# Two attention layers on eight cores: the opening of the first attention reordered, with 23 extra matmuls around the input transposes

## The chip, the cores and the metric

The kernel runs as one program on the 8 cores of one Trainium2 chip, with no traffic between cores. The metric is the device time of the slowest core in microseconds (us), the median of several executions.

## The reference

Two transformer layers on an input of 2 x 512 x 512: attention with 32 heads of width 16, an octonion feed-forward net with ternary weights, causal attention with latent keys and values, and a low-rank mixture. The change touches the first attention alone:

```python
x = x + _layernorm(_L0_attn_ref(_layernorm(x, axis=-1), L0_attn_attn_qkvw, ...), axis=-1)
...
qkv = x @ attn_qkvw + attn_qkvb
qkv = qkv.reshape(B, S, 3, HEADS, hd)
...
scores = jnp.einsum('bhqd,bhkd->bhqk', q, k) * scale
probs = jax.nn.softmax(scores, axis=-1)
ctx = jnp.einsum('bhqk,bhkd->bhqd', probs, v)
```

## The kernel before, in words

Each core holds the 512 tokens of one batch and computes all of the first attention for them. The later stages (`middle`, `layer1`) are separate blocks behind barriers and are the same text before and after. Every fp32 product is made of three matmuls on a high and a low part of both operands (`three`, L165), so one projection of 512 x 512 x 128 is 4 chunks x 3 = 12 matmuls of 512 columns. The high part is written by ScalarE (ACT) from PSUM, the low part by VectorE (DVE) as the rest.

The order is written out by hand, engine by engine, and held by semaphores. In `heads_and_attention0`:

- **The opening.** SP loads the input, the query and key weights, three ternary weights, then the value weights (`raw[2]`, the row `x_res<-in_qkvw`, L339). DVE normalises four tiles of 128 tokens, PE transposes them (L549, 16 matmuls on `ident`), ACT and DVE split them. Weights are split too: the high part by ACT (`high_weights`, L761), the low part of the key and value weights by POOL (L377, L382), of the query weights by DVE (L729).
- **The projections.** `heads_half` (PE) makes heads' chunk m in the order query 0, key 0, query 1, key 1 and so on; four chunks stand ahead of the attention (`AHEAD = 4`), the others in the attention steps that `HEADS_IN` names: `{4: 4, 5: 5, 6: 6, 9: 7}`. `out(m)` on ACT (L771) and on DVE (L617) writes the high and low part of chunk m. The four value tiles (`values_half`) run in steps 0 to 3 (`VALUES_IN`), each also 12 matmuls; ACT copies them out (L778).
- **The stacks.** A head's operands are gathered into a stack by 3 DMAs of 64 KB (`load_head`, L190). After chunks 0 and 1 are out (`out_lo` of 2), SP issues the loads of heads 0 and 1, then of the next sets of four heads; ACT issues those of heads 2 and 3. One semaphore covers two heads.
- **The attention steps.** Step n (32 of them, four query blocks for each set of 4 heads, and a tail of 8) has 4 first scores (L483), their maxima on DVE (`maximum`, L682, two of two heads each), 7 steps later the second scores (L501) and exponents on ACT (L789), 8 steps later the context (L514). `beside(n)` puts projections behind the first scores of a step. On DVE the low part of a projected chunk stands between the two maxima of the step after it, and `ternary_step` (L653, L659) stands behind the maxima of steps 1 to 7.

```python
VALUES_IN = {t: t for t in range(NT)}
...
if n == 0:
    pe.wait_ge(out_lo, 7)
```

The second line is in `context`: bank 6, which the context writes, has to be free of chunk 6 first.

Of the kernel before, what the change touches and what calls it, by code (L numbers as in the profile page):

```python
# [17 lines left out]
ACT = mybir.ActivationFunctionType  # L18
# [3 lines left out]
P = 128  # L22
# [171 lines left out]
def heads_and_attention0(nc, st, sb, sems, psum, bank, a, ident, neghalf, xT_hi, xT_lo, x_res, wkv, qk, v0, ctx0,  # L194
# [55 lines left out]
    GROUPS = (slice(0, NT // 2), slice(NT // 2, NT))  # L250

    (small_in, bias_v_in, ident_ok, zeroed, stat, aggr, eps_added, rstd_ok, x_normed, turned, xT_hi_ok, xT_lo_ok,
     w_hi_ok, wq_lo_ok, wk_lo_ok, wv_lo_ok, qbias_ok, proj, out_hi, out_lo, v_done, v_rows_ok) = sems(
        st, "A_small_in A_bias_v_in A_ident A_zeroed A_stat A_aggr A_eps A_rstd A_normed A_turned A_xT_hi A_xT_lo A_w_hi "
            "A_wq_lo A_wk_lo A_wv_lo A_qbias A_proj A_out_hi A_out_lo A_v_done A_v_rows")
    x_in = sems(st, "A_x_in0 A_x_in1")
    w_in = sems(st, "A_wq_in A_wk_in A_wv_in")
    t_cleared, tern_in, summed, totalled, means_ok, down_ok, limits_ok, scales_ok, above_ok, minus_ok = sems(
# [33 lines left out]
    M_TURN_LAG, C_ROWS_LAG, C_TURN_LAG = NB, BEHIND + NB, BEHIND + 2 + NB  # L292

    HEAD_BANKS = (4, 5, 6, 7, 6, 7, 6, 7)
    HEADS_IN = {4: 4, 5: 5, 6: 6, 9: 7}
    AHEAD = 4
    VALUES_IN = {t: t for t in range(NT)}

    def v_bank(t):  # L300
        return bank[4 + t % 2]
# [8 lines left out]
    with nc.Block() as block:  # L310
        @block.sync
        def _(sp):
            def load(t, heads=range(G)):
                sp.wait_ge(ones_ok, FILLS[t])
                sp.wait_ge(out_lo, 2 * (t // 2 + 1))
                if t == SETS:
                    sp.wait_ge(rescored, NB * G)
                for h in heads:
                    load_head(sp, stack_of(t, h), qk, t * G + h, stack_in[t % SETS][h // 2])

            def maxima(t):
# [12 lines left out]
            sp.dma_start(up, a["upT"]).then_inc(tern_in, 16)  # L334
            sp.dma_start(down_main, a["downT"]).then_inc(tern_in, 16)
            sp.wait_ge(t_cleared, 3)
            for n in range(2):
                sp.dma_start(down_rem[n * DI:n * DI + REM], a["down_restT"][n]).then_inc(tern_in, 16)
            sp.dma_start(raw[2], w_v[:, :, 2 * D:3 * D]).then_inc(w_in[2], 16)  # L339
            sp.dma_start(v_bias[:, :], a["qkvb"][2 * D:3 * D].rearrange("(a n) -> a n", a=1)  # L340
                         .to_broadcast([P, D])).then_inc(bias_v_in, 16)
            sp.dma_start(signs[:, :, :], a["signs"]).then_inc(signs_in, 16)

            load(0, range(0, 2))
            load(1)
# [88 lines left out]

        @block.tensor
        def _(pe):
            def heads_half(m, half):
                n, cols = m % 2, slice(m // 2 * P, (m // 2 + 1) * P)
                if half == 0:
                    pe.wait_ge(wk_lo_ok if n else wq_lo_ok, m // 2 + 1)  # L440
                    if m == 4:
                        pe.wait_ge(out_lo, 3)
                    elif m == 5:
                        pe.wait_ge(mrow_ok, 1)
                    elif m == 6:
                        pe.wait_ge(out_lo, 5)
                    elif m == 7:
                        pe.wait_ge(mrow_ok, 2)
                chunks = range(half * KC // 2, (half + 1) * KC // 2)
                mm = three(pe, bank[HEAD_BANKS[m]], [(w_hi[n][:, c, cols], w_lo[n][:, c, cols], xT_hi[:, c, :], xT_lo[:, c, :])  # L450
                                                     for c in chunks], start=(half == 0), stop=(half == 1))
                if half == 1:
                    mm.then_inc(proj, 1)

            def values_half(t, half):
# [12 lines left out]

            def beside(n):
                for half in (0, 1):  # L470
                    if n in VALUES_IN:
                        values_half(VALUES_IN[n], half)
                    if n in HEADS_IN:
                        heads_half(HEADS_IN[n], half)

            def first_scores(n, h):
                t, q = divmod(n, NB)
# [8 lines left out]
            def second_scores(n, h):  # L486
                t, q = divmod(n, NB)
                if n == 0 and h == 0:
                    pe.wait_ge(v_rows_ok, NT)
                if q == 0 and h == 0:  # L490
                    pe.wait_ge(max_in, (t + 1) * 16 * G)
                if n >= ALONE:
# [11 lines left out]
            def context(n):  # L504
                t, q = divmod(n, NB)
                pe.wait_ge(exped, (n + 1) * G)
                if n == 0:
                    pe.wait_ge(out_lo, 7)
                if q == 0:
                    pe.wait_ge(v_ok, t + 1)  # L510
                    if t:
# [7 lines left out]
            def turn_maxima(t):  # L519
                pe.wait_ge(msplit_ok, t + 1)  # L520
                if t == 0:
                    pe.wait_ge(means_ok, 2)
                elif t < 3:
                    pe.wait_ge(out_lo, 4 + 2 * t)
                else:
                    pe.wait_ge(normed, t - 2)
                if t:
                    pe.wait_ge(mrow_ok, t)
# [5 lines left out]
            def turn_context(t):  # L534
# [5 lines left out]
                    mm = pe.transpose(bank[7][:, q * P:(q + 1) * P], cT[:, q * P:(q + 1) * P], ident[:, :])  # L540
                mm.then_inc(c_turned, 1)

            pe.wait_ge(ident_ok, 1)
            for t in range(QT):
                pe.wait_ge(x_normed, t + 1)
                if t >= 2:
                    pe.wait_ge(xT_lo_ok, t - 1)
                for c in range(KC):
                    mm = pe.transpose(bank[t % 2][:, c * P:(c + 1) * P], xn[:, t % 2, c * P:(c + 1) * P], ident[:, :])  # L549
                mm.then_inc(turned, 1)  # L550
            pe.wait_ge(xT_lo_ok, QT)
            for m in range(AHEAD):
                heads_half(m, 0)
                heads_half(m, 1)

            for n in STEPS:
                again, weigh = after(n, BEHIND), after(n, BEHIND + 1)
# [31 lines left out]
        def _(dve):  # L589
# [21 lines left out]
                                  xT_hi[:, :, t * P:(t + 1) * P].bitcast(F32), ALU.subtract).then_inc(xT_lo_ok, 1)  # L611

            def out(m):
                of_k, c = m % 2, m // 2
                dve.wait_ge(out_hi, m + 1)
                hi, lo = (2, 3) if of_k else (1, 0)
                dve.scalar_tensor_tensor(out=qk[:, lo, c, :], in0=bank[HEAD_BANKS[m]],  # L617
                                         scalar=bias[:, KC + c:KC + c + 1] if of_k else bias_q[:, c:c + 1],
                                         in1=qk[:, hi, c, :].bitcast(F32), op0=ALU.add,
                                         op1=ALU.subtract).then_inc(out_lo, 1)  # L620

# [134 lines left out]
        def _(act):  # L756
# [9 lines left out]
                               ACT.Copy).then_inc(xT_hi_ok, 1)  # L766

            def out(m):
                of_k, c = m % 2, m // 2
                act.wait_ge(proj, m + 1)  # L770
                act.activation(qk[:, 2 if of_k else 1, c, :], bank[HEAD_BANKS[m]], ACT.Identity,  # L771
                               bias=bias[:, KC + c:KC + c + 1] if of_k else bias_q[:, c:c + 1]).then_inc(out_hi, 1)

            def value_rows(t):
                act.wait_ge(v_done, t + 1)
# [36 lines left out]
            high_weights(1)  # L812
            act.wait_ge(qbias_ok, 1)
            out(0)
            out(1)
            act.wait_ge(ones_ok, 2)
            act.wait_ge(out_lo, 2)
            for h in (2, 3):
                load_head(act, stack_of(0, h), qk, h, stack_in[0][1])
            high_weights(2)  # L820
            out(2)
            out(3)
            for n in STEPS:
                again = after(n, BEHIND)
                m_turn = turn_after(n, M_TURN_LAG)
# [999 lines left out]
```

## Time and profile before

| | us |
|---|---|
| median of 3 runs (450.22 to 451.03) | 450.6 |
| the profiled execution | 451.46 |
| its span on the slowest core (core 2) | 449.6 |
| spans of the eight cores | 442.0 to 449.6 |

The profile is of core 2 in one execution. Its views are the page (busy shares), the spans of the cores, a timeline (each row: start, length, engine, line, operation, what is written and read, and in brackets the idle time ahead with what ended it), the DMA issues, and windows, which give busy time and TensorE's granted clock for a stretch.
### The profile page before, as it was taken

The numbers are of one execution on the slowest core, as the hardware profiler recorded it, in microseconds if no ns is written. First come the engines' busy times: TensorE is split into PE (matmuls) and PEld (weight loads), VectorE is DVE, ScalarE is ACT, GpSimd is POOL, SyncE is SP. The second block draws the span as 40 slices with busy tenths as digits, with TensorE's granted clock in tenths as the row PEclk, the third lists the DMA queues.
The fourth block names the chain that finished last, engine by engine and source line by source line (L and its number), as shares of the span: only waits on it lengthen the run. The fifth ranks groups of instructions, "written<-read, shape, count | busy, mean of one in ns | idle before, by whom it ended". The sixth has DMA issues, their size and how long they took to land. (4 is left out here: it accounts for less than half of the span.)

```text
span 449.6 us, 5393 instructions; the slowest of 8 cores (442.0 to 449.6 us)
## 1 busy us (share of the span) xinstructions
PE 385.4 (86%) x1859; PEld 275.0 (61%) x1859; DVE 266.0 (59%) x486; ACT 212.8 (47%) x368; POOL 174.1 (39%) x250
## 2 busy tenths in 40 slices
PE   1767999999999887799999999689799999996753
PEld 1555653333333227588888889467588888886542
DVE  4435898788888703544848443544666665676242
ACT  2521234677777683212223130684576667676200
POOL 3424045883554500101302100074275667874400
PEclk9996996999999898778888888778889999999968
DMA  7965230344311104100000020467113444430000
GB/s 206 321 101 104 41 72 3 56 73 72 61 28 40 59 1 152 60 0 0 1 0 0 2 93 1 186 225 226 56 31 158 187 188 187 160 122 0 2 0 23
DMA packets 13739, 37.09 MB, mean 82 GB/s; under 512 B 3036, under 2 KB 3180, under 8 KB 11408
## 3 DMA queue, kind: packets, MB, share of 16 engines
q1 hardware_dynamic: 13424, 36.35, 26.9%
q10 hardware_dynamic: 288, 0.39, 0.6%
q8 instruction: 15, 0.25, 0.2%
q14 instruction: 12, 0.10, 0.1%
HBM read 30.05 MB, written 0.26 MB: 67 GB/s over the span
## 5 line engine op out<-in xcount | busy, mean ns | idle before, releaser
L682 DVE TENSOR_REDUCE negmax<-psum 128x2 f32<-128x1024 f32 x64 | 75.6, 1218 | 20.1 <-PE psum L483 19.5
L925 POOL TENSOR_TENSOR rstdC<-vepsC,neghalf 128x1 f32<-128x1 f32 x16 | 8.8, 552 | 91.7 <-DVE vepsC L1109 91.7
L1387 POOL TENSOR_TENSOR wq_lo<-wq_raw,wq_hi 128x2048 fp32r<-128x2048 f32 x8 | 36.7, 4587 | 14.6 <-ACT wq_hi L1562 14.6
L1387 POOL TENSOR_TENSOR wo_lo<-wo_raw,wo_hi 128x2048 fp32r<-128x2048 f32 x7 | 32.2, 4605 | 25.7 <-ACT wo_hi L1590 25.7
L789 ACT ACTIVATE x_res<-psum 128x512 f32<-128x512 f32 (+1 forms) x56 | 34.0, 663 | 12.6 <-PE psum L501 11.9
L789 ACT ACTIVATE wkv_raw<-psum 128x512 f32<-128x512 f32 (+1 forms) x58 | 33.9, 635 | 10.4 <-PE psum L501 10.1
L1668 DVE TENSOR_TENSOR lat_lo<-psum,lat_hi 64x256 fp32r<-64x256 f32 (+1 forms) x32 | 17.5, 556 | 19.7 <-ACT lat_hi L1580 13.2
L999 PE MATMUL psum<-m_down,qk 128*128 128x512 f32 x96 | 27.4, 441 | 0.0
L1062 ACT ACTIVATE ternary<-psum,tern_scales 128x512 f32<-128x512 f32 (+1 forms) x12 | 7.7, 638 | 39.1 <-PE psum L985 39.1
L1668 DVE TENSOR_TENSOR l_pT_lo<-psum,l_pT_hi 128x512 fp32r<-128x512 f32 (+1 forms) x24 | 13.1, 596 | 21.2 <-ACT l_pT_hi L1602 21.2
L999 PEld LDWEIGHTS psum<-m_down,qk 128*128 128x128 f32 x96 | 20.3, 219 | 3.9
L1602 ACT ACTIVATE l_pT_hi<-psum 128x512 fp32r<-128x512 f32 (+1 forms) x24 | 11.1, 527 | 23.6 <-PE psum L1477 23.6
L985 PE MATMUL psum<-m_gate,tT_hi 128*128 128x512 f32 (+1 forms) x48 | 19.7, 411 | 0.0
L1596 ACT ACTIVATE psum<-psum,l_negmax 128x512 f32<-128x512 f32 (+3 forms) x32 | 15.9, 498 | 8.0 <-DVE l_negmax L1686 8.0
L985 PE MATMUL psum<-m_gate,tT_lo 128*128 128x512 f32 (+1 forms) x48 | 19.3, 403 | 0.0
L985 PE MATMUL psum<-m_up,tT_hi 128*128 128x512 f32 (+1 forms) x48 | 19.3, 402 | 0.0
L985 PE MATMUL psum<-m_up,tT_lo 128*128 128x512 f32 (+1 forms) x48 | 19.3, 402 | 0.0
L1694 DVE TENSOR_SCALAR x_res<-psum,l_rden 128x512 f32<-128x512 f32 (+3 forms) x32 | 17.6, 551 | 1.1
L501 PE MATMUL psum<-stack 50*128 50x512 f32 x40 | 15.8, 505 | 1.5 <-ACT wkv_raw L789 1.1
L501 PE MATMUL psum<-m_up 50*128 50x512 f32 x40 | 15.5, 466 | 1.0 <-ACT x_res L789 0.6
L405 POOL TENSOR_SCALAR m_down<-ternary 128x64 fp32r<-128x64 f32 x64 | 13.6, 253 | 6.2 <-PE psum L501 6.2
L1477 PE MATMUL psum<-ident,x_res 128*128 128x128 f32 x80 | 11.5, 297 | 4.9 <-DVE lat_lo L1668 3.4
(272 smaller groups left out, 1065.6 us busy)
## 6 DMA issues: line engine op xcount, KB each, us to landing
wq_raw<-in_wq SPq DMA_DIRECT2D x7, 1024.0 KB, 6.8
wo_raw<-in_wo SPq DMA_DIRECT2D x7, 1024.0 KB, 4.8
m_up<-qk SPq DMA_DIRECT2D x30, 64.0 KB, 2.3
stack<-qk SPq DMA_DIRECT2D x24, 64.0 KB, 2.3
v<-in_x SPq DMA_DIRECT2D x2, 512.0 KB, 5.6
ctx<-in_qkvw SPq DMA_DIRECT2D x1, 1024.0 KB, 9.8
wkv_raw<-in_qkvw SPq DMA_DIRECT2D x1, 1024.0 KB, 13.2
x_res<-in_qkvw SPq DMA_DIRECT2D x1, 1024.0 KB, 17.4
```

Source lines behind the costliest of these rows:

```text
L405: pool.tensor_scalar(dst, src, sign, 1.0, ALU.mult, ALU.mult).then_inc(built, 1)
L501: pe.matmul(bank[again_bank(n, h)], stack[rows, K_SIDE, q * P:(q + 1) * P], stack[rows, Q_SIDE, :], start=True, stop=True).then_inc(rescor ...
L682: dve.tensor_reduce(negmax[t % 2][:, q, 2 * pair:2 * pair + 2], psum[:, 2 * pair:2 * pair + 2, :], AX_X, ALU.max, negate=True).then_inc(ma ...
L789: act.activation(pT[n % 2][:, heads, :], psum[:, at:at + width, :], ACT.Exp).then_inc(exped, width)
L985: mm = pe.matmul(dst, s[:, c, :], mats[c], start=(n == 0), stop=(n == 2 * KC - 1))
L999: mm = pe.matmul(bank[1][:, :], s[:, n, :], m_down[:, n, :], start=(n == 0 and s is hT_hi), stop=(n == NHC - 1 and s is hT_lo))
L1387: pool.tensor_tensor(flat(lo), flat(raw), flat(hi).bitcast(F32), ALU.subtract).then_inc(sem, 1)
L1477: mm = pe.transpose(bank[bk][:, col:col + P], probs[:, PROB_AT[q] + t * P:PROB_AT[q] + (t + 1) * P], ident[:, :])
L1596: act.activation(bank[bk][:, at:at + (q + 1) * P], bank[bk][:, at:at + (q + 1) * P], ACT.Exp, bias=negmax[:, q:q + 1], accum_out=den[:, q: ...
L1602: act.activation(pT_hi[:, at:at + width], bank[bk][:, col:col + width], ACT.Copy).then_inc(pT_hi_ok, 1)
L1668: dve.tensor_tensor(dst, src, hi.bitcast(F32), ALU.subtract).then_inc(sem, 1)
L1694: dve.tensor_scalar(probs[:, PROB_AT[q]:PROB_AT[q] + (q + 1) * P], bank[bk][:, at:at + (q + 1) * P], rden[:, q:q + 1], None, ALU.mult).the ...
```

## The change

- PE: 10 matmuls on the first stack's ones (`keep_busy`) ahead of the transposes, 5 after the second transposed tile, 8 after the fourth. They write bank 7, which nothing reads before it is overwritten. `busy_done` is a new semaphore that the stack loads wait for.
- Value tile 0 moves from step 0 to ahead of the attention; tiles 1, 2, 3 move to steps 0, 1, 2. Chunks 4 to 7 move from steps 4, 5, 6, 9 to steps 3, 4, 5, 6, and their order becomes query 2, query 3, key 2, key 3, with other banks.
- ACT splits the value weights between `out(0)` and `out(1)`, where it was after its DMA issues. It issues the loads of heads 1 and 3, SP those of 0 and 2.
- The waits follow: `context(0)` waits for all 8 low parts (it waited for 7), the second scores for 6, sets of heads from the fifth on for 8.

```diff
-    HEAD_BANKS = (4, 5, 6, 7, 6, 7, 6, 7)
-    HEADS_IN = {4: 4, 5: 5, 6: 6, 9: 7}
+    Q, K = 0, 1
+    HEADS = ((Q, 0), (K, 0), (Q, 1), (K, 1), (Q, 2), (Q, 3), (K, 2), (K, 3))
+    HEAD_BANKS = (4, 5, 6, 7, 6, 4, 7, 6)
+    HEADS_IN = {3: 4, 4: 5, 5: 6, 6: 7}
     AHEAD = 4
-    VALUES_IN = {t: t for t in range(NT)}
+    VALUES_IN = {0: 1, 1: 2, 2: 3}
...
             def load(t, heads=range(G)):
                 sp.wait_ge(ones_ok, FILLS[t])
-                sp.wait_ge(out_lo, 2 * (t // 2 + 1))
+                if t == 0:
+                    sp.wait_ge(busy_done, 1)
+                sp.wait_ge(out_lo, 2 * (t // 2 + 1) if t < SETS else 8)
...
-            load(0, range(0, 2))
+            load(0, (0, 2))
...
                 if n == 0 and h == 0:
                     pe.wait_ge(v_rows_ok, NT)
+                    pe.wait_ge(out_lo, 6)
...
                 if n == 0:
-                    pe.wait_ge(out_lo, 7)
+                    pe.wait_ge(out_lo, 8)
...
+            def keep_busy(times):
+
+                for _ in range(times):
+                    mm = pe.matmul(bank[7], fresh[0][:, K_SIDE, 0:P], fresh[0][:, K_SIDE, :], start=True, stop=True)
+                return mm
+
+            pe.wait_ge(ones_ok, 1)
+            keep_busy(10)
             pe.wait_ge(ident_ok, 1)
...
                 mm.then_inc(turned, 1)
+                if t == 1:
+                    keep_busy(5)
+            keep_busy(8).then_inc(busy_done, 1)
             pe.wait_ge(xT_lo_ok, QT)
             for m in range(AHEAD):
-                heads_half(m, 0)
-                heads_half(m, 1)
+                project_heads(m, 0)
+                project_heads(m, 1)
+            project_values(0, 0)
+            project_values(0, 1)
...
             out(0)
+            high_weights(2)
             out(1)
             act.wait_ge(ones_ok, 2)
+            act.wait_ge(busy_done, 1)
             act.wait_ge(out_lo, 2)
-            for h in (2, 3):
-                load_head(act, stack_of(0, h), qk, h, stack_in[0][1])
-            high_weights(2)
+            for h in (1, 3):
+                load_head(act, stack_of(0, h), qk, h, stack_in[0][h // 2])
             out(2)
             out(3)
+            value_rows(0)
```

**The order on ACT around the stack loads.** In `m_down<-x_res` the value weights are split (`m_down` holds their high part); `qk<-psum` is the high part of a chunk. Before:

```order
L761 ACTIVATE wkv_lo<-wkv_raw 128x2048
L771 ACTIVATE qk<-psum,q_bias_scaled 128x512
L771 ACTIVATE qk<-psum,qkv_bias 128x512
L190 DMA stack<-qk 16x2x512 x6
L761 ACTIVATE m_down<-x_res 128x2048
L771 ACTIVATE qk<-psum,q_bias_scaled 128x512
L771 ACTIVATE qk<-psum,qkv_bias 128x512
L778 ACTIVATE v<-psum 128x512 x4
```

and in the changed kernel:

```order
L780 ACTIVATE wkv_lo<-wkv_raw 128x2048
L790 ACTIVATE qk<-psum,q_bias_scaled 128x512
L780 ACTIVATE m_down<-x_res 128x2048
L790 ACTIVATE qk<-psum,qkv_bias 128x512
L190 DMA stack<-qk 16x2x512 x6
L790 ACTIVATE qk<-psum,q_bias_scaled 128x512
L790 ACTIVATE qk<-psum,qkv_bias 128x512
L797 ACTIVATE v<-psum 128x512 x4
```

The split of the value weights now stands ahead of the high part of chunk 1 and of the six DMAs.

**The order on DVE in steps 4 and 5.** `negmax<-psum` is a pair of maxima, `qk<-psum` the low part of a chunk, `ternary<-ternary` a pass over ternary weights. Before:

```order
L682 TENSOR_REDUCE negmax<-psum 128x2 x2
L653 TENSOR_SCALAR ternary<-ternary,limits 128x1360
L682 TENSOR_REDUCE negmax<-psum 128x2
L617 SCALAR_TENSOR_TENSOR qk<-psum,q_bias_scaled,qk 128x512
L682 TENSOR_REDUCE negmax<-psum 128x2
L659 SCALAR_TENSOR_TENSOR ternary<-ternary,limits 128x1360
L682 TENSOR_REDUCE negmax<-psum 128x2
L617 SCALAR_TENSOR_TENSOR qk<-psum,qkv_bias,qk 128x512
```

and now:

```order
L701 TENSOR_REDUCE negmax<-psum 128x2
L636 SCALAR_TENSOR_TENSOR qk<-psum,q_bias_scaled,qk 128x512
L701 TENSOR_REDUCE negmax<-psum 128x2
L672 TENSOR_SCALAR ternary<-ternary,limits 128x1360
L701 TENSOR_REDUCE negmax<-psum 128x2
L636 SCALAR_TENSOR_TENSOR qk<-psum,q_bias_scaled,qk 128x512
L701 TENSOR_REDUCE negmax<-psum 128x2
L678 SCALAR_TENSOR_TENSOR ternary<-ternary,limits 128x1360
```

Low parts stand in steps 4 to 7, where they stood in steps 5 to 7 and 10. DVE therefore does one more of them ahead of the first context.

**The order on PE at its start.** `psum<-stack` of 128x512 are the extra matmuls, `psum<-ident` the transposes, which stood in one run of 16:

```order
L552 MATMUL psum<-stack 128x512 x10
L563 MATMUL psum<-ident,ternary 128x128 x8
L552 MATMUL psum<-stack 128x512 x5
L563 MATMUL psum<-ident,ternary 128x128 x8
L552 MATMUL psum<-stack 128x512 x8
```

## Rows read from the trace of the kernel before

**Rows 1.** The page: span, then busy time and share of each engine.

```profile
span 449.6 us, 5393 instructions; the slowest of 8 cores (442.0 to 449.6 us)
...
PE 385.4 (86%) x1859; PEld 275.0 (61%) x1859; DVE 266.0 (59%) x486; ACT 212.8 (47%) x368; POOL 174.1 (39%) x250
```

**Rows 2.** Timeline of core 2, 0 to 26 us: start, length, what [idle before].

```profile
2.13 1.45 POOL L182 MEMSET stack<- 128x512 f32 x3
...
7.12 0.46 SPq L339 DMA_DIRECT2D x_res<-in_qkvw  x1
...
8.82 1.94 PE L549 MATMUL psum<-ident,ternary 128*128 128x128 f32 x8 [8.82 <-DVE ternary L605]
...
12.22 2.17 PE L549 MATMUL psum<-ident,ternary 128*128 128x128 f32 x8 [1.46 <-DVE ternary L605]
...
16.49 0.77 PE L165 MATMUL psum<-xT_hi,wkv_hi 128*128 128x512 f32 x1 [2.10 <-DVE m_down L729]
...
19.19 0.63 PE L165 MATMUL psum<-xT_hi,wkv_hi 128*128 128x512 f32 x1
...
19.61 0.63 PE L165 MATMUL psum<-xT_lo,wkv_hi 128*128 128x512 f32 x1
...
22.18 0.40 PE L165 MATMUL psum<-xT_hi,wkv_lo 128*128 128x512 f32 x1
...
22.41 0.39 PE L165 MATMUL psum<-xT_lo,wkv_lo 128*128 128x512 f32 x1
...
24.46 0.69 ACT L771 ACTIVATE qk<-psum,qkv_bias 128x512 fp32r<-128x512 f32 x1 [2.03 <-PE psum L165]
```

**Rows 3.** DMA issues, whole span: queue, count, size of one, us to landing.

```profile
x_res<-in_qkvw SPq DMA_DIRECT2D x1, 1024.0 KB, 17.4
```

**Rows 4.** Timeline of core 2, 26 to 48 us, columns as in rows 2.

```profile
26.02 5.18 ACTq L190 DMA_DIRECT2D stack<-qk  x6
...
31.25 1.91 ACT L761 ACTIVATE m_down<-x_res 128x2048 fp32r<-128x2048 f32 x1 [6.10 <-issue]
...
33.24 4.51 POOL L382 TENSOR_TENSOR m_gate<-x_res,m_down 128x2048 fp32r<-128x2048 f32 x1 [8.26 <-ACT m_down L761]
...
34.97 1.22 PE L483 MATMUL psum<-stack 48*128 48x512 f32 x4 [4.97 <-DMA stack<-qk]
...
37.81 0.80 PE L165 MATMUL psum<-m_down,xT_hi 128*128 128x512 f32 x1 [1.61 <-POOL m_gate L382]
...
42.64 0.73 PE L483 MATMUL psum<-stack 48*128 48x512 f32 x4
```

**Rows 5.** Windows of core 2, with TensorE's granted clock as PEclk.

```profile
core 2: us, PE busy (x) PEld busy (x) DVE busy (x) ACT busy (x) POOL busy (x), PEclk, DMA share, GB/s
...
34.80:41.60 6.80, 5.01 (x13) 3.56 (x14) 3.82 (x5) 0.00 (x0) 3.88 (x3) 0.50 0.54 99
...
68.90:75.80 6.90, 6.56 (x28) 1.90 (x28) 5.76 (x8) 2.85 (x6) 4.26 (x10) 0.51 0.01 3
...
200.00:225.00 25.00, 25.00 (x123) 21.84 (x122) 17.32 (x35) 7.35 (x13) 5.26 (x7) 0.81 0.00 1
```

**Rows 6.** Timeline of core 2, 48 to 72 us, columns as in rows 2.

```profile
50.52 2.36 DVE L682 TENSOR_REDUCE negmax<-psum 128x2 f32<-128x1024 f32 x2 [0.39 <-PE psum L483]
...
68.39 0.74 DVE L617 SCALAR_TENSOR_TENSOR qk<-psum,q_bias_scaled,qk 128x512 fp32r<-128x512 f32 x1
...
69.24 1.93 PE L514 MATMUL psum<-wkv_raw,ternary 128*32 128x512 f32 x8 [0.88 <-ACT x_res L789]
```

**Rows 7.** Timeline of core 2, PE alone, 74 to 90 us: the contexts.

```profile
74.34 1.74 PE L514 MATMUL psum<-x_res,ternary 128*32 128x512 f32 x8
...
80.31 1.06 PE L514 MATMUL psum<-wkv_raw,ternary 128*32 128x512 f32 x8
...
83.40 1.06 PE L514 MATMUL psum<-x_res,ternary 128*32 128x512 f32 x8
```

More of the change, by code:

```diff
@@ L252, in heads_and_attention0 @@
     (small_in, bias_v_in, ident_ok, zeroed, stat, aggr, eps_added, rstd_ok, x_normed, turned, xT_hi_ok, xT_lo_ok,
-     w_hi_ok, wq_lo_ok, wk_lo_ok, wv_lo_ok, qbias_ok, proj, out_hi, out_lo, v_done, v_rows_ok) = sems(
+     w_hi_ok, wq_lo_ok, wk_lo_ok, wv_lo_ok, qbias_ok, proj, out_hi, out_lo, v_done, v_rows_ok, busy_done) = sems(
         st, "A_small_in A_bias_v_in A_ident A_zeroed A_stat A_aggr A_eps A_rstd A_normed A_turned A_xT_hi A_xT_lo A_w_hi "
-            "A_wq_lo A_wk_lo A_wv_lo A_qbias A_proj A_out_hi A_out_lo A_v_done A_v_rows")
+            "A_wq_lo A_wk_lo A_wv_lo A_qbias A_proj A_out_hi A_out_lo A_v_done A_v_rows A_busy_done")
     x_in = sems(st, "A_x_in0 A_x_in1")
@@ L436, in _, with project_heads @@
         def _(pe):
-            def heads_half(m, half):
-                n, cols = m % 2, slice(m // 2 * P, (m // 2 + 1) * P)
+            def project_heads(m, half):
+                n, chunk = HEADS[m]
+                cols = slice(chunk * P, (chunk + 1) * P)
                 if half == 0:
-                    pe.wait_ge(wk_lo_ok if n else wq_lo_ok, m // 2 + 1)
+                    pe.wait_ge(wk_lo_ok if n == K else wq_lo_ok, chunk + 1)
                     if m == 4:
@@ L443, in heads_half @@
                     elif m == 5:
+                        pe.wait_ge(v_rows_ok, 3)
+                    elif m == 6:
                         pe.wait_ge(mrow_ok, 1)
-                    elif m == 6:
+                    elif m == 7:
                         pe.wait_ge(out_lo, 5)
-                    elif m == 7:
-                        pe.wait_ge(mrow_ok, 2)
                 chunks = range(half * KC // 2, (half + 1) * KC // 2)
@@ L453, in heads_half, with project_values @@
                     mm.then_inc(proj, 1)
-            def values_half(t, half):
+            def project_values(t, half):
                 toks = slice(t * P, (t + 1) * P)
@@ L471, in beside @@
                     if n in VALUES_IN:
-                        values_half(VALUES_IN[n], half)
+                        project_values(VALUES_IN[n], half)
                     if n in HEADS_IN:
-                        heads_half(HEADS_IN[n], half)
+                        project_heads(HEADS_IN[n], half)
             def first_scores(n, h):
@@ L522, in turn_maxima @@
                     pe.wait_ge(means_ok, 2)
-                elif t < 3:
-                    pe.wait_ge(out_lo, 4 + 2 * t)
-                else:
+                elif t == 1:
+                    pe.wait_ge(out_lo, 7)
+                elif t >= 3:
                     pe.wait_ge(normed, t - 2)
@@ L613, in out @@
             def out(m):
-                of_k, c = m % 2, m // 2
+                which, c = HEADS[m]
                 dve.wait_ge(out_hi, m + 1)
-                hi, lo = (2, 3) if of_k else (1, 0)
+                hi, lo = (2, 3) if which == K else (1, 0)
                 dve.scalar_tensor_tensor(out=qk[:, lo, c, :], in0=bank[HEAD_BANKS[m]],
-                                         scalar=bias[:, KC + c:KC + c + 1] if of_k else bias_q[:, c:c + 1],
+                                         scalar=bias[:, KC + c:KC + c + 1] if which == K else bias_q[:, c:c + 1],
                                          in1=qk[:, hi, c, :].bitcast(F32), op0=ALU.add,
@@ L768, in out @@
             def out(m):
-                of_k, c = m % 2, m // 2
+                which, c = HEADS[m]
                 act.wait_ge(proj, m + 1)
-                act.activation(qk[:, 2 if of_k else 1, c, :], bank[HEAD_BANKS[m]], ACT.Identity,
-                               bias=bias[:, KC + c:KC + c + 1] if of_k else bias_q[:, c:c + 1]).then_inc(out_hi, 1)
+                act.activation(qk[:, 2 if which == K else 1, c, :], bank[HEAD_BANKS[m]], ACT.Identity,
+                               bias=bias[:, KC + c:KC + c + 1] if which == K else bias_q[:, c:c + 1]).then_inc(out_hi, 1)
             def value_rows(t):
```

## The prediction

> **What bounds the kernel now.** The page comes first: PE is busy for 86% of the 449.6 us span, and the cores' spans run from 442.0 to 449.6 us with the same program [rows 1]. So the whole is PE's, but a busy share says nothing of the opening, where this change lies, and some us come and go with where a core's clock falls.
>
> Then the timeline of core 2, the slowest. The reader should see three things in it. (a) In the opening PE starts projecting at 16.49 us. Its matmuls start 0.42 us apart (19.19, 19.61), later 0.23 us apart (22.18, 22.41) [rows 2]. The clock rises between: 0.42 us is the pace at 1.2 GHz, 0.23 at 2.4. (b) PE ends its four chunks at about 30.0 us and stands 4.97 us, until 34.97, when the last stacks land, 8.95 us after the issues began at 26.02 [rows 4]. It stands again until 37.81 us for the low value weights. POOL makes those in 4.51 us from 33.24, after 8.26 us idle, because ACT split the weights only at 31.25, behind its six DMA issues [rows 4]. (c) In this pause the clock falls: it is 0.50 from 34.8 to 41.6 us [rows 5]. From the start of value tile 0 at 37.81 to step 1's scores at 42.64 it takes 4.8 us [rows 4]; at the 0.23 us pace the 12 matmuls take 2.8.
>
> In steps 3 to 7, DVE is the one that ends last. Its maxima of step 3 start at 50.52, the low part that frees the context's bank ends at 68.39 + 0.74 = 69.13, and the first context starts at 69.24 [rows 6]. From there each context starts 3.09 us after the last one (80.31 to 83.40), except that chunk 7 lies in step 9: 74.34 to 80.31 is 5.97 us [rows 7].
>
> **The change, part by part.**
>
> *The 23 extra matmuls.* At the 0.42 us pace ten take 4.2 us. The first of three ones memsets (2.13, 1.45 us for three) is done at about 2.6 us, so the ten end near 6.9, ahead of the transposes at 8.82: no cost. The next five stand behind the second tile, from 10.8 for 2.1 us, and run up to 0.7 us into the transposes of 12.22 [rows 2]. The last eight hold the first projection until at most 16.49 + 2.1 = 18.6. Against it, if the clock is up by 16.5, the slow matmuls up to 21 save 11 x 0.19 = 2.1 us. I cost both ends at nothing, because ACT covers them: chunk 1 is not wanted before 26.4 (next part). From 18.6, with the clock up after three matmuls, chunks 0 and 1 need 3 x 0.42 + 21 x 0.23 = 6.1 us, until 24.7. Without that cover the cost would be 2.1. Chunks 2 and 3 end by 30.3 and are covered by the low value weights, due at 31.0.
>
> *The split of the value weights ahead of chunk 1.* They land 17.4 us after their issue at 7.12, so at 24.5 us [rows 2, 3]. ACT takes 1.91 us for the split [rows 4], until 26.4. Only then come chunk 1's high part (0.69 us, at 24.46 before) [rows 2] and its low part on DVE (0.74, by [rows 6]). With the hand-overs the loads start at about 28.0 us instead of 26.02: 2.0 us lost, and the last stack lands at 37.0 instead of 34.97. POOL starts on the low value weights at 26.5, 6.7 us sooner, and has them at 31.0.
>
> *Heads 1 and 3 on ACT, 0 and 2 on SP.* The first pair of heads lands after three issues on each queue, about 3 us sooner; but step 0 ends with its second pair, and that one still waits for the twelfth load. One issue takes 5.18 / 6 = 0.86 us on either queue [rows 4], as before. Nothing. The new wait on `busy_done` ends by 18.6 and is covered by 9 us.
>
> *Value tile 0 ahead of the attention.* It runs from 31.0 to 33.8 at the fast pace or 36.1 at the slow one, both ahead of the last stack at 37.0: hidden. Step 0 then starts its tile, now tile 1, at 37.0 plus 0.7 for the scores, 37.7, as before at 37.81. What is left of this part is the clock. If it is up, step 1 comes at 40.8 instead of 42.64: 1.8 us gained. If it is down as long as before: 0. The pause of 4.97 us is now cut by 12 matmuls into two of 2 to 3 us, so I take about five fewer matmuls at the slow pace, 5 x 0.19 = 1.0 us, and keep 0 and 1.8 as ends.
>
> *One low part more ahead of the first context.* DVE needs 18.6 us from 50.52 to 69.13 [rows 6]; with 0.74 us more it is 19.35. Step 3 1.0 us sooner gives 49.5 + 19.35 = 68.9: 0.25 us is left of the 1.0. With 0 gained before, 0.75 is lost; with 1.8, 1.05 is left. At best DVE takes it up in its idle time and all 1.8 stay.
>
> *Chunk 7 out of step 9.* 5.97 - 3.09 = 2.88 us, of which 1.74 - 1.06 = 0.68 is the context at the slow clock (the context took 1.74 us there, 1.06 in the next two steps) [rows 7]. Gain 2.2. Least: 0.8, if ACT's exponents had used that time to catch up. Most: 2.9. The 12 matmuls now in step 6 instead of value or key work there change nothing, since steps 3 to 6 each held 12 before too.
>
> *Waits for `out_lo` of 6 and 8.* The second scores of step 7 need low part 6, done in step 5; the fifth set's loads need 8, done in step 7, and SP is at them in step 8. Nothing. POOL's later work is earlier, and nobody waits for it.
>
> *The sum.* 0.25 + 2.2 = 2.45 us less. The profiled execution took 451.46 us (the 449.6 span and 1.9 around it), which becomes 449.0. The median of 450.6 lies 0.86 below the profiled run, so the forecast is 448.1. What follows the attention moves along unchanged.
>
> A rule speaks against denser matmuls. After the attention the granted clock is 0.81 (200 to 225 us), where PE is busy for 25.00 of 25.00 us [rows 5]; in the opening it is 0.50 or 1.00. If 0.81 were to come on in steps 0 to 6 as PE's pause is filled, their 7 x 12 matmuls would take 0.23 / 0.81 = 0.284 instead of 0.23 us. That is 84 x 0.054 = 4.5 us more, 452.6 in all. The Trainium skill, TensorE: Matmul & The Clock Gate, "Seeing it yourself", says that 13/16 of the clock is granted once three cores of a die run dense matmuls; by that rule the sum would be the 452.6, by the rows it is 448.1.
>
> **The rivals.**
>
> *The clock is down in step 0 as long as before.* For: PE still stands from about 34.3 to 37.0 for the last stack. Against: it stood 4.97 us before. Then -0.75 + 2.2 = 1.45 less: 449.1, still faster.
>
> *The clock is up in step 0 and the second slow stretch goes too.* From 68.9 to 75.8 it is 0.51 [rows 5], and the contexts in it are 74.34 - 69.24 = 5.10 us apart against 3.09 [rows 6, 7]. 1.05 + 2.2 + 2.0 = 5.25 less: 445.3. Against: the steps before it are as dense as they were.
>
> *No change, by that second stretch.* With no projection in step 9, the clock may take one more step to rise: 2.0 us back, 449.1 + 2.0 = 451.1 with the clock down in step 0, 450.1 with the forecast. It decides if the clock is still 0.50 when step 9's context is over.
>
> *Slower, by the clock staying down from the pause through steps 1 and 2.* Each of these then costs 4.8 - 2.8 = 2.0 us more: 449.1 + 4.0 = 453.1. It decides if the clock is not back by step 1's tile. For: in the changed kernel PE works in shorter pieces there. Against: 3.8 us of dense matmuls brought it back at 41.6.
>
> *Slower, by 0.81 in the attention:* 452.6, above. Against: steps 1 to 6 are dense before too, and the page shows the full clock there.
>
> *The change doesn't do what it says:* the extra matmuls leave the clock at 1.2 GHz in the opening. By the covers above the end doesn't move for it.
>
> **How the numbers follow.** A measurement of this kernel tells about 0.2%, 0.9 us, from no change: faster is under 449.7, slower over 451.5. Forecast 0.43, clock down as before 0.19, both stretches better 0.08, no change 0.17, slower by the clock down 0.10, by 0.81 0.03. Faster 0.70, same 0.17, slower 0.13. The range from 446.0 to 451.2 holds the forecast with its bounds (447.3 with the clock up, 449.5 with the least for chunk 7), the next case and the no-change case; it leaves out the ends.
>
> **What would show it.** Right: the stack loads begin near 28.0 us on core 2, later than 26.0; the value weights' split starts at 24.5 and POOL's low part ends near 31; the matmuls reach 0.23 us before 21 us, with no gain at the loads; step 0's tile begins near 37.7; DVE's low part ends last before the first context, which starts between 68 and 70; the next contexts but one are 3.1 to 3.8 us apart where 5.97 stood. Wrong: loads that start before 26 us, a granted clock of 0.50 through step 1 or beyond 76 us, 0.81 before 150 us, or a context interval over 5 us at step 9.

## The result, and the profile after

The changed kernel takes 446.87 us (median of 8 runs) beside 450.7 us for the kernel before (8 runs): ratio 0.989, 95% interval 0.9864 to 0.9917, so 5.0 us less by the ratio (3.7 to 6.1) and 3.8 by the medians. The two differ in part because some executions of any of these kernels are disturbed on one die, and the ratios and intervals leave those out (for e7 and e10 below too few are left for a ratio) while the medians keep them. Run again as a control the changed kernel gave 0.9884 (0.9849 to 0.9919). The direction was forecast, the size not: 448.1 was predicted, a gain of 2.5 us, which lies outside the interval.

The page after, slowest core (core 4): the span, then TensorE (PE) busy.

```profile
span 443.1 us, 5439 instructions; the slowest of 8 cores (428.9 to 443.1 us)
...
PE 387.8 (88%) x1882; PEld 277.0 (63%) x1882; DVE 264.7 (60%) x486; ACT 212.7 (48%) x368; POOL 174.2 (39%) x250
```

PE is busy 2.4 us longer than in [rows 1], with the span 6.5 us shorter. This profiled run is the changed kernel's fastest (444.95 us), the one before lay above its median, so 6.5 is too much. After the last context of the first attention the slowest core needed 282.4 us before (core 2, 167.16 to 449.6) and 282.7 now (core 4, 160.39 to 443.1), so in this pair of profiles the whole difference lies ahead of that point, where the change is. Of the eight cores all ran at 0.81 from 200 to 225 us before and only two do now, but the slowest core is one of these both times, so this is not where its time comes from.

The timeline of core 4 after, PE, 0 to 52 us: start, length, what [idle before].

```profile
2.71 4.63 PE L552 MATMUL psum<-stack 128*128 128x512 f32 x10 [2.71 <-POOL stack L182]
...
9.80 1.39 PE L552 MATMUL psum<-stack 128*128 128x512 f32 x5
...
13.85 2.09 PE L552 MATMUL psum<-stack 128*128 128x512 f32 x8
16.20 0.47 PE L165 MATMUL psum<-xT_hi,wkv_hi 128*128 128x512 f32 x1 [0.26 <-DVE m_down L748]
16.50 0.40 PE L165 MATMUL psum<-xT_lo,wkv_hi 128*128 128x512 f32 x1
...
27.79 0.40 PE L165 MATMUL psum<-xT_hi,m_down 128*128 128x512 f32 x1
31.50 0.52 PE L165 MATMUL psum<-m_down,xT_hi 128*128 128x512 f32 x1 [3.31 <-POOL m_gate L386]
...
35.71 0.40 PE L165 MATMUL psum<-m_down,xT_lo 128*128 128x512 f32 x1
36.04 0.73 PE L488 MATMUL psum<-stack 48*128 48x512 f32 x4
36.70 0.50 PE L165 MATMUL psum<-m_down,xT_hi 128*128 128x512 f32 x1
...
39.81 0.73 PE L488 MATMUL psum<-stack 48*128 48x512 f32 x4
```

Read it against [rows 2, 4]. The extra matmuls end at 15.9 and the projection starts at 16.20, 0.23 to 0.3 us apart from the first. PE then stands from 28.2 to 31.50 for the low value weights, and the scores at 36.04 show no wait: they follow value tile 0 directly, the stacks are there by then. Step 1 starts at 39.81, where the slowest core before had 42.64. The same core before had 43.36.

ScalarE (ACT) and GpSimd (POOL) of the same core, 24 to 32 us.

```profile
24.91 1.92 ACT L780 ACTIVATE m_down<-x_res 128x2048 fp32r<-128x2048 f32 x1 [4.89 <-DMA x_res<-in_qkvw]
26.73 0.67 ACT L790 ACTIVATE qk<-psum,qkv_bias 128x512 fp32r<-128x512 f32 x1
28.30 3.95 ACTq L190 DMA_DIRECT2D stack<-qk  x6
...
26.91 4.54 POOL L386 TENSOR_TENSOR m_gate<-x_res,m_down 128x2048 fp32r<-128x2048 f32 x1 [1.79 <-ACT m_down L780]
```

ACT waits for the value weights as forecast, but its six issues take 3.95 us, not the 5.18 of [rows 4]: 0.66 us each instead of 0.86.

VectorE (DVE) and the contexts of core 4, from step 3's maxima on.

```profile
47.69 2.36 DVE L701 TENSOR_REDUCE negmax<-psum 128x2 f32<-128x1024 f32 x2 [0.39 <-PE psum L488]
...
65.70 0.74 DVE L636 SCALAR_TENSOR_TENSOR qk<-psum,qkv_bias,qk 128x512 fp32r<-128x512 f32 x1
...
66.54 1.93 PE L520 MATMUL psum<-wkv_raw,ternary 128*32 128x512 f32 x8 [0.87 <-ACT x_res L808]
...
71.65 1.61 PE L520 MATMUL psum<-x_res,ternary 128*32 128x512 f32 x8
...
75.28 1.06 PE L520 MATMUL psum<-wkv_raw,ternary 128*32 128x512 f32 x8
...
78.38 1.06 PE L520 MATMUL psum<-x_res,ternary 128*32 128x512 f32 x8
```

From the maxima to the first context it takes 18.85 us, against 18.72 in [rows 6]: the additional low part costs next to nothing. Before, DVE stood for 0.20 us at 58.15 and 0.38 us at 67.25, both times for scores of PE; now it stands once, for 0.18 us, so idle time took up more than half of the 0.74 us. The interval over step 9 is 3.63 us (71.65 to 75.28), where [rows 7] had 5.97.

Windows of core 4, with the granted clock as PEclk.

```profile
29.80:31.80 2.00, 0.30 (x1) 0.30 (x2) 1.34 (x1) 0.00 (x0) 2.00 (x2) 1.00 0.85 184
31.80:35.30 3.50, 3.50 (x10) 2.69 (x9) 2.29 (x4) 1.27 (x2) 0.57 (x2) 0.51 0.69 158
36.00:39.80 3.80, 3.80 (x19) 2.85 (x18) 2.36 (x2) 0.60 (x1) 0.00 (x0) 1.00 0.57 103
66.00:72.80 6.80, 6.26 (x28) 1.89 (x28) 5.88 (x8) 3.02 (x6) 6.80 (x16) 0.50 0.00 0
```

The clock falls behind the pause as before, but now value tile 0 takes the slow matmuls (31.8 to 35.3), and step 0 from 36.0 on runs at 1.00. The second slow stretch, 6.8 us long, begins just ahead of the first context, as in [rows 5], and so 2.9 us sooner. On core 3 it is 24 us long, a window of that core:

```profile
63.50:87.40 23.90, 23.21 (x86) 7.85 (x87) 14.75 (x18) 11.85 (x22) 19.83 (x63) 0.50 0.18 34
```

### The profile page after: what moved, and what is told of

Its sections match the earlier page's. It is cut to its first block and busy times, and to the rows that moved or that the text cites. A ratio compares the mean times of both kernels' runs of the same rounds, so it can differ in the third digit from the quotient of the medians.

```text
span 443.1 us, 5439 instructions; the slowest of 8 cores (428.9 to 443.1 us)
## 1 busy us (share of the span) xinstructions
PE 387.8 (88%) x1882; PEld 277.0 (63%) x1882; DVE 264.7 (60%) x486; ACT 212.7 (48%) x368; POOL 174.2 (39%) x250
## 5 line engine op out<-in xcount | busy, mean ns | idle before, releaser
L1408 POOL TENSOR_TENSOR wo_lo<-wo_raw,wo_hi 128x2048 fp32r<-128x2048 f32 x7 | 32.2, 4606 | 25.7 <-ACT wo_hi L1611 25.7
L1020 PE MATMUL psum<-m_down,qk 128*128 128x512 f32 x96 | 27.4, 441 | 0.0
L507 PEld LDWEIGHTS psum<-stack 50*128 50x128 f32 x40 | 6.8, 195 | 15.8 <-ACT wkv_raw L808 8.0
```

The costliest lines, as they stand in the source:

```text
L507: pe.matmul(bank[again_bank(n, h)], stack[rows, K_SIDE, q * P:(q + 1) * P], stack[rows, Q_SIDE, :], start=True, stop=True).then_inc(rescor ...
L1020: mm = pe.matmul(bank[1][:, :], s[:, n, :], m_down[:, n, :], start=(n == 0 and s is hT_hi), stop=(n == NHC - 1 and s is hT_lo))
L1408: pool.tensor_tensor(flat(lo), flat(raw), flat(hi).bitcast(F32), ALU.subtract).then_inc(sem, 1)
```

## The experiments

The table sets them side by side. The middle columns are medians over the eight cores of the profiled execution: when ACT's loads start, when step 1's scores start, when the first context starts, when the last context starts. The column us is the median of all executions.

| kernel | loads | step 1 | first context | last context | us | ratio to before |
|---|---|---|---|---|---|---|
| before | 25.8 | 42.4 | 69.0 | 165.0 | 450.7 | 1 |
| changed | 27.5 | 39.0 | 65.7 | 160.9 | 446.87 | 0.989 (0.9864 to 0.9917) |
| e1, no extra matmuls | 27.6 | 37.9 | 64.6 | 159.8 | 445.18 | 0.9893 (0.9815 to 0.9972) |
| e2, before, heads swapped | 25.3 | 40.9 | 67.5 | 162.5 | 451.45 | 0.9978 (0.9954 to 1.0002) |
| e3, heads not swapped | 27.5 | 40.9 | 67.6 | 161.1 | 448.56 | 0.9901 (0.9863 to 0.994) |
| e4, value tile 0 in step 0 | 27.5 | 42.8 | 69.6 | 163.4 | 451.69 | 0.9997 (0.9981 to 1.0014) |
| e5, chunk 7 in step 9 | 27.9 | 39.9 | 64.4 | 162.4 | 449.08 | 0.9935 (0.9914 to 0.9957) |
| e6, before, early split | 27.6 | 42.3 | 68.8 | 166.5 | 452.29 | 1.0012 (0.9982 to 1.0042) |
| e7, chunk 1 ahead of the split | 24.2 | 38.9 | 65.6 | 160.2 | 448.51 | none |
| e8, pause filled | 27.6 | 37.9 | 64.6 | 158.9 | 444.37 | 0.976 (0.9687 to 0.9833) |
| e15, the same again | 27.7 | 37.9 | 64.6 | 158.8 | 445.44 | 0.9884 (0.9843 to 0.9925) |
| e9, pause and steps 7, 8 filled | 27.7 | 37.9 | 64.9 | 157.7 | 444.69 | 0.9859 (0.983 to 0.9888) |
| e14, only steps 7, 8 filled | 27.5 | 39.2 | 66.3 | 157.9 | 444.73 | 0.9858 (0.9825 to 0.9891) |
| e13, as e9, no extra matmuls | 27.4 | 39.0 | 66.0 | 158.7 | 444.91 | 0.985 (0.9819 to 0.9882) |
| e11, as e8, no extra matmuls | 27.5 | 39.2 | 65.9 | 161.1 | 445.52 | 0.9874 (0.9847 to 0.9902) |
| e10, before, pause filled | 25.7 | 40.6 | 67.2 | 163.6 | 450.76 | none |
| e12, changed, control | 27.6 | 39.0 | 65.8 | 161.0 | 446.63 | 0.9884 (0.9849 to 0.9919) |

The kernel before took 451.41, 451.98, 450.78 and 451.41 us beside e1 to e4, e5 to e8, e9 to e12 and e13 to e15.

**e1_no_extra** leaves out the 23 unread matmuls and the waits for `busy_done`.

```diff
-            keep_busy(10)
...
-                    keep_busy(5)
-            keep_busy(8).then_inc(busy_done, 1)
```

> The changed kernel without the 23 extra matmuls. My theory (they are covered): the stack loads still start near 28.3 us and the time stays within 1 us of the changed kernel, since in its trace chunk 1's high part waits until 26.73 for the split of the value weights. Rival (the warm start is worth it): the first tile and the projection run at the 0.42 us pace, PE ends its four chunks near 30 instead of 28 us, value tile 0 follows without a pause, and the clock is another one in step 0: then the time is 1 to 2 us longer, because step 0's tile falls into a stretch at 0.50, or shorter if the clock never falls.

0.9893, with a wide interval: no loss is seen. The clock rises at 18 to 23 us instead of 6 to 12, and yet step 1 is 1.1 us sooner. The chunks end later, so PE's pause is shorter (2.32 us on core 3 of e1, 3.31 on core 4 above), and the clock falls behind it on one core of eight, where it falls on seven with the 23.

**e2_before_interleaved** is the kernel before with the changed kernel's heads for each queue, **e3_after_paired** the changed one with those of before.

```diff
-            load(0, range(0, 2))
+            load(0, (0, 2))
...
-            for h in (2, 3):
-                load_head(act, stack_of(0, h), qk, h, stack_in[0][1])
+            for h in (1, 3):
+                load_head(act, stack_of(0, h), qk, h, stack_in[0][h // 2])
```

> The kernel before, with the loads of heads 1 and 3 on ACT and 0 and 2 on SP, nothing else changed. Prediction on record: no effect, issues stay 0.86 us apart (5.18 us for six). Theory formed from the changed kernel's trace, where six took 3.95 us: with the two queues writing different halves of the stack's rows an issue takes 0.66 us, the last stack lands 1 to 1.5 us sooner, ACT reaches the value weights' split 1.2 us sooner, and the kernel is about 1.2 us faster. Rival: the 3.95 us come from a quieter DMA at the later start; then the six still take 5.2 us here.

> The changed kernel with the loads as before (heads 0 and 1 on SP, 2 and 3 on ACT). By the theory of the two halves, ACT's six issues take 5.2 us again, the last stack lands near 37.5 instead of 36.0 us and the time is 1 to 1.5 us longer. By the rival of the quieter DMA, 3.95 us and the same time.

This is the step called "nothing", and it isn't. ACT's six issues take 3.90 to 3.94 us in e2 and 4.97 to 5.18 in e3, on every core. Step 0's scores of e3, core 5, loads begun at 27.44:

```profile
36.41 0.74 PE L488 MATMUL psum<-stack 48*128 48x512 f32 x4 [1.37 <-DMA stack<-qk]
```

They wait for the last stack 8.97 us after the first issue, the 8.95 of [rows 4]. In e2, core 0, with loads begun at 26.91, the two pairs come apart:

```profile
31.43 0.50 PE L483 MATMUL psum<-stack 48*128 48x512 f32 x2 [0.58 <-DMA stack<-qk]
...
33.76 0.50 PE L483 MATMUL psum<-stack 48*128 48x512 f32 x2 [1.82 <-DMA stack<-qk]
```

The last is there after 6.85 us, 2.1 us sooner. Without the swap the changed kernel's step 1 is 1.9 us later: step 0's scores start at 36.4 instead of 35.1 (medians), and from there to step 1 it takes 4.5 us instead of 3.8, as the clock is still down in step 0 on some cores. In the whole time e3's ratio lies 0.001 above the changed kernel's, well inside the intervals, so the swap's share of the end is not settled. In the kernel before the swap brings step 1 1.5 us forward, of which 0.5 is there when the loads begin, and the total 1.0 us (-0.1 to 2.1).

**e4_tile0_in_step0** moves value tile 0 out of the pause.

```diff
-            project_values(0, 0)
-            project_values(0, 1)
...
+                if n == 0:
+                    project_values(0, 0)
+                    project_values(0, 1)
```

> The changed kernel with value tile 0 moved from ahead of the attention into step 0, ahead of tile 1: PE's pause from 28 to 36 us is empty again. My theory: the clock falls in the pause, step 0 holds 24 matmuls, step 1's scores start 2.8 us later for the tile and up to 2 us more for the clock: 3 to 4.8 us slower than the changed kernel. Rival: the filled pause is worth only the tile's 2.8 us at most, since DVE sets the time of the first context: 1.5 to 2.8 us slower.

The gain is gone: step 1 comes 3.9 us later, and the total is at 0.9997, though the last context still starts 1.6 us sooner than before. So the gain hangs on 12 matmuls lying in a pause that was there anyway. The rest of the change makes that pause usable and moves chunk 7 into the slot that comes free, which is why this price and that of chunk 7 below are not to be added.

**e5_chunk7_in_step9** puts chunk 7 back, with bank 7 and waits that fit (the first context waits for 7 low parts again).

```diff
-    HEADS_IN = {3: 4, 4: 5, 5: 6, 6: 7}
+    HEADS_IN = {3: 4, 4: 5, 5: 6, 9: 7}
```

> The changed kernel with chunk 7 back in step 9 and bank 7, as before. Theory: moving it out was worth what the slot costs, so the interval between the second and third context goes back from 3.1 to about 5.3 us on a core whose clock is up (5.3 to 6.0 before, 3.1 after), the attention ends 2.1 us later (2.25 less the 0.16 us by which the low part delays the first context), and the ratio to the kernel before goes from 0.989 to about 0.994. Rival (the least of the prediction, 0.8 us): the exponents catch up in that time, a later interval shrinks below 3.1 us, and the ratio stays near 0.991. Rival (the opening, not chunk 7, gives all): ratio 0.989.

0.9935, so 0.0045 or 2.0 us of the gain gone, as the first theory said; the two intervals just touch (0.9914 and 0.9917). The way differs: with step 6 free the first context comes 1.2 us sooner than in the changed kernel, though its step 1 is 0.9 us later. The interval at step 9 is then 5.8 to 6.8 us on the eight cores, not the 5.3 expected, and takes back more than that.

**e6_before_split_early** moves the split of the value weights alone.

```diff
             out(0)
+            high_weights(2)
             out(1)
```

> The kernel before with only the split of the value weights moved ahead of chunk 1's high part. Theory: the stack loads start about 2 us later (near 28 instead of 26), POOL has the low value weights by 31 instead of 37.8, and step 0's value tile then waits for the last stack alone, which lands near 37: its start stays within 0.5 us of before, as does step 1's, and the ratio is 0.998 to 1.002. Rival: the pause on TensorE grows by the 2 us, the clock is down for longer, and the kernel is 1 to 2 us slower (ratio 1.002 to 1.005).

1.0012: no difference. The loads start 1.8 us later and step 1 comes where it was. Alone this edit trades one wait for the other; in the changed kernel it makes room for value tile 0, which needs the low value weights.

**e7_out1_first** takes chunk 1's high part ahead of that split.

```diff
             out(0)
-            high_weights(2)
             out(1)
+            high_weights(2)
```

> The changed kernel with chunk 1's high part ahead of the split of the value weights on ScalarE, so that the loads don't wait for the split. Chunk 1's matmuls end at 22.2 us by the trace, so SyncE's loads start near 24 us instead of 28.3; ScalarE's six issues lie behind the split still, at 26.8 instead of 28.3. Theory A: what ends step 0's wait is now value tile 0 at the slow clock (31.5 to 35.9 us), not the loads; step 0 doesn't start sooner, ratio 0.989 as the changed kernel. Theory B (the prediction's: the 2.0 us of later loads are lost): step 0 and all behind it come 1.5 us sooner, ratio 0.986.

The loads begin 3.3 us sooner and step 1 0.1 us sooner: theory A as far as step 1; for the total there is no ratio. So the 2.0 us by which the change delays the loads are not on the path to step 1; value tile 0 at the slow clock is. On cores 5 and 7, where the clock stayed up behind the pause, step 1 starts at 37.3 and 36.9 us, on the six others at 38.4 to 39.6.

**e8_fill_pause** and **e15_fill_pause_again** fill PE's pause.

```diff
+            for _ in range(13):
+                pe.matmul(bank[0], xT_hi[:, 0, 0:P], xT_hi[:, 0, :], start=True, stop=True)
             project_values(0, 0)
```

> The changed kernel with 13 more matmuls with an unread result (0.23 us each, 3.0 us) between chunk 3 and value tile 0, in TensorE's pause from 27.9 to 31.5 us; nothing waits for them. Theory: the clock then doesn't fall at 30 to 32 us, value tile 0 ends near 34.3 instead of 35.9, and step 1's scores come at the loads' start plus 10.1 us (38.3 where 39.8 stood), so 1 to 1.5 us sooner, ratio 0.986, unless the stretch at the slow clock from 63 us takes it back. Rival: the clock falls for another reason than the pause and is 0.50 from 30 us all the same; ratio 0.989. Rival (denser matmuls are punished): the clock stands at 0.81 or 0.50 for longer afterwards, ratio over 0.990.

> The changed kernel with only the pause filled, once more on this chip. Theory: step 1's scores near 37.8 us on all cores, 1.2 us sooner than the changed kernel's 39.0; the ratio is 0.983 to 0.987, and the 0.976 of the first time was an interval from few executions. Rival: 0.976 again, so that filling the pause is worth 5 us and more than the clock in step 0.

The clock does not fall at 30 us on any core, and step 1 is 1.1 us sooner both times. The first ratio, 0.976, rests on two executions and did not hold: the second is 0.9884, which is the changed kernel's, where 0.983 to 0.987 was expected. A sooner step 1 is not seen at the end.

**e9_fill_steps** fills the pause as e8 does and adds eight small matmuls in steps 7 and 8, **e14_steps_only** has those eight alone, **e13_steps_pause_no_extra** has both fillings but not the 23.

```diff
+                if n == BEHIND:
+                    pe.wait_ge(out_lo, 7)
+                if n in (BEHIND, BEHIND + 1):
+                    for _ in range(4):
+                        pe.matmul(bank[7][:, 0:P], ident[:, :], ident[:, :], start=True, stop=True)
```

> The changed kernel with the 13 matmuls in the pause (as in the last of the runs before) and eight more small ones with an unread result where TensorE stands for the exponents in steps 7 and 8. Theory: the stretch at 0.50 that starts at 63 to 70 us on most cores begins in those two gaps; with them filled it is gone on more cores, each such core gains 1.3 to 2 us, and the ratio is 0.972 to 0.976 where it was 0.976. Rival: the gaps are short of what matters (the light steps 9 to 11 bring the fall), the clock falls in the same places, and the ratio stays 0.976. Rival: the eight matmuls delay the first context by over 0.5 us.

> The changed kernel with only the gaps of steps 7 and 8 filled; the pause stays. Theory: the clock falls at 30 us as in the changed kernel (step 1's scores at 38.5 to 40 us) but not at 63 to 70 us; the attention ends 1.5 to 2 us sooner than the changed kernel's 160 us on the cores that had two slow records there, and the ratio is 0.985 to 0.987. If that stretch costs the slowest core nothing (rival), the ratio stays 0.989.

> The changed kernel without its 23 matmuls in the opening, with the pause (13 matmuls) and the gaps of steps 7 and 8 filled. Theory: the 23 are worth nothing for the time, the loads start as before at 27 to 28 us, and the ratio is within 0.003 of that with all three (0.986). Rival: without them the last chunks end at 29 to 30 us, the 13 push value tile 0 by 1 us or more, and the ratio is 0.989 or above. No core's clock falls between 60 and 90 us by either.

A window of core 0 in e9, 60 to 90 us:

```profile
60.00:90.00 30.00, 28.44 (x169) 12.23 (x168) 26.17 (x30) 21.50 (x41) 26.16 (x77) 1.00 0.29 53
```

and its contexts in the timeline:

```profile
65.33 1.07 PE L520 MATMUL psum<-wkv_raw,ternary 128*32 128x512 f32 x8
68.43 1.06 PE L520 MATMUL psum<-x_res,ternary 128*32 128x512 f32 x8
71.52 1.06 PE L520 MATMUL psum<-wkv_raw,ternary 128*32 128x512 f32 x8
```

In all three kernels the slow stretch from 63 to 88 us is gone on all eight cores; contexts are 3.10 us apart from the first. The attention ends 2.2 to 3.2 us sooner than in the changed kernel, and the ratio is 0.985 to 0.986 three times, against 0.9884 and 0.989: 1.1 to 1.8 us, with intervals that overlap. So a gain is likely and not shown, and the 0.972 to 0.976 expected of e9 was missed. The rival of a first context more than 0.5 us later falls: its distance from step 1 goes from 26.7 to 27.1 us. A part of what the attention gains is lost behind it: the slowest core of e9 and of e13 needs 285.6 and 285.5 us after its last context, where the changed kernel's needs 282.7. Why is open.

**e11_fill_no_extra** is e8 without the 23.

> The changed kernel without its 23 matmuls in the opening but with the 13 in the pause. Theory: the 23 are worth nothing, since the split of the value weights covers chunk 1 with or without them; with the 13 the chunks end about 1 us later than with both, the fillers end near 31.5 to 32 and value tile 0 up to 1 us later, so the ratio is 0.976 to 0.979, against 0.976 with both. Rival (the clock up since 6 to 8 us is what pays): ratio over 0.984.

0.9874 beside 0.9884 for e15. With the pause filled the 23 bring step 1 1.1 to 1.3 us forward (e15 against e11, e9 against e13); with the pause open they push it back by 1.1 (the changed kernel against e1). In the total neither shows, and the 0.976 to 0.979 expected of e11 was missed with e8's first ratio.

**e10_before_filled** fills the pause of the kernel before, moving no work.

```diff
+            for _ in range(20):
+                pe.matmul(bank[0], xT_hi[:, 0, 0:P], xT_hi[:, 0, :], start=True, stop=True)
...
+                    for _ in range(8):
+                        pe.matmul(v_bank(0), xT_hi[:, 0, 0:P], xT_hi[:, 0, :], start=True, stop=True)
```

> The kernel before with 20 unread matmuls (4.6 us) after chunk 3 and 8 more (1.9 us) between step 0's scores and its value tile, so that its pause from 30 to 37.8 us is filled but no work is moved. Theory: the clock stays up, the value tile takes 2.8 us from 37.8, step 1's scores come near 40.8 instead of 42.6, and the ratio is 0.995 to 0.996: what the clock alone is worth. What is left of the changed kernel's gain (0.989) is then the value tile in the pause and chunk 7. Rival (the clock falls anyway, by time and not by the pause): ratio 1.000. Rival (fillers end late and delay the tile): slower, 1.002.

Step 1 comes 1.9 us sooner, as the clock's price says, but the total is 450.76 beside 450.78, where 0.995 to 0.996 was expected. The second slow stretch is gone on five of the eight cores; on the slowest (448.8 us) it came at 67.9 to 74.7 us all the same. What the clock alone is worth at the end stays open.

**e12_after_again** is the control.

> The changed kernel itself, once more, as a control on the same chip as the three others: ratio 0.987 to 0.991, TensorE's clock 0.50 from 30 to 36 us on most cores, value tile 0 at the slow pace, and step 1's scores 11.2 to 11.6 us after the loads start.

It repeats the changed kernel in every column, within 0.3 us.

## Why the prediction was right in direction and wrong in size

- **The 23 matmuls, priced at nothing.** No price is seen in the total (e1, e11, e13). The reason was incomplete: they end the chunks sooner, lengthen the pause and so bring the clock down for value tile 0.
- **The split ahead of chunk 1, 2.0 us lost.** The loads did start at 28.04 us on core 2, but e7 shows that this costs nothing at step 1, as the tile behind the low value weights ended later than the stacks.
- **The heads' swap, "Nothing".** This is the step that failed. The prediction took 0.86 us for an issue on either queue "as before"; measured is 0.66. The last stack lands 6.9 us after the first issue, not 8.95, and step 0's tile starts near 36 us instead of 37.7. At step 1 that is worth 1.9 us (e3), as large as any term of the sum but one. At the end its share is not shown: without the swap the ratio is 0.9901 beside 0.989, and the forecast, 0.994, lies at the edge of that interval too. So the swap accounts for most of the miss at step 1; in the total the runs do not separate it from the two mis-sized terms below.
- **The clock in step 0, 1.0 us.** Mis-sized: 1.5 us without the swap (42.4 to 40.9, e3). With it step 0 runs at full pace, because the slow matmuls fell into value tile 0, and step 1 comes 3.5 us sooner (42.4 to 39.0) where 1.0 was in the sum.
- **One low part more, -0.75.** Mis-sized: 0.13 us (18.85 against 18.72), near the "at best" named there. DVE was also not alone in setting the first context: in e5, with as many low parts ahead of it as before but no chunk in step 6, it comes 24.6 us after step 1 instead of 26.6.
- **Chunk 7, 2.2.** Held: 2.0 by e5, with intervals that touch.
- **The rivals.** The second slow stretch did not go, and was longer on some cores: 24 us on cores 1 and 3, with contexts 4.55 us apart. That is the mechanism of the no-change rival, and a clock of 0.50 beyond 76 us was one of the signs of being wrong. It did not decide the time: in every profile the cores with the 24 us stretch ran at 1.00 after the attention, and none of them was the slowest. No core of the changed kernel had 0.81 before 172 us, so the rival with denser matmuls did not occur, nor did the clock stay down in steps 1 and 2.
- **The sum.** With the measured sizes it is 3.5 - 0.1 + 2.2 = 5.6 us, inside the 3.7 to 6.1 of the ratio. The first context came at 64.7 to 67.7 us on the eight cores, not at 68 to 70.

## What to carry to other kernels

Before pricing a reordered DMA at nothing, look at what each issue of it costs: which transfers share a queue changed an issue from 0.86 to 0.66 us here, with the same count and size. Put real work into a pause first (4.8 us here, by e4), and unread matmuls second: in steps 7 and 8 they kept the clock up and were worth 1 to 2 us, inside the noise, and in the opening no gain was seen. A gain at one step need not reach the end (e8, e15, e10), so read the milestones of the slowest core beside the medians and the total.

## What the hardware showed that was not expected

**Issue time by head.** With heads 0 and 1 on SyncE and 2 and 3 on ACT, SyncE's first twelve loads took 9.83 us and ACT's six 5.18 (e3, core 5); with 0 and 2 on SyncE and 1 and 3 on ACT it was 8.11 and 3.95 (changed kernel, core 4). Why is open. The order is not the only thing that counts: in e7, which has the second order but starts the loads at about 24 us, ACT's six take 3.88 to 4.90 us.

**A slow stretch of 24 us.** TensorE's clock was at 0.50 from 63.5 to 87.4 us while PE was busy for 23.21 of 23.90 us, with the scores and contexts of step 7 and later, which use 48, 50 or 32 of the array's 128 rows or columns. It was seen on 16 cores in eight of the ten profiled versions with these gaps open (not in e4 and e5), and none of these 16 showed 0.81 at 200 to 225 us. Which of these things brings it is not shown; filling the gaps in steps 7 and 8 removed it.

**0.81 by pairs of cores.** After the attention core 4 stays at 0.81 and core 6 of the same die at full clock, in the same execution of the changed kernel; the same window of each:

```profile
200.00:225.00 25.00, 25.00 (x114) 21.45 (x113) 13.93 (x28) 5.89 (x10) 3.45 (x5) 0.81 0.00 1
...
200.00:225.00 25.00, 24.04 (x120) 19.70 (x119) 15.06 (x31) 6.58 (x11) 3.44 (x5) 1.00 0.00 1
```

Core 6 ends at 434.5 us, core 4 at 443.1, and cores 4 and 5 share the one, 6 and 7 the other. The Trainium skill, TensorE: Matmul & The Clock Gate, "Seeing it yourself", says that 13/16 takes the whole die once three of its cores run dense matmuls; here all four are dense (PE busy for 24.0 to 25.0 of the 25 us) and two of them are at full clock, so the trace differs. What decides it is open. In 89 executions of the changed kernel and its variants the lowest mean clock of a core lay between 0.86 and 0.905, and in each the slowest core was one with a mean clock in that range. In two, one of e7 and one of e8, no core was under 0.92, and the kernel took 436.19 and 438.6 us.
